# Products of zeros on TensorE in its long waits and ahead of the first single fills of a four-layer attention kernel

### What is the reference?

```python
for i in range(4):                      # x: 4 x 1024 tokens x 128
    xn = layer_norm(x)
    x = x + mha(xn, causal + alibi)     # 16 heads of 8, softmax(q k^T / sqrt(8) + mask) v
    xn = layer_norm(x)
    x = x + (gelu(xn @ ffn1.T) @ ffn2.T)
x = _layernorm(x0 + layer_norm(x))
x = _layernorm(x + ternary_ffn(x))      # 128 -> 512 -> 512 -> 512 -> 128, silu and gelu
x = _layernorm(x + differential_attention(x))
x = _layernorm(x + top1_of_8_experts(x))
```

### What does the change do?

The list of TensorE gets products of zeros, written to PV_BANK, ahead of certain tasks and so ahead of the waits inside them: 14, 3, 5 and 8 f32 products of 128x128 ahead of `turn2` of side 1, `q` of side 1, `q` of side 2 and `turn` of side 14; 16 and 4 bf16 products of 256 columns ahead of the first two `turn_max`; and one such bf16 product ahead of each single fill until the first `values`. Nothing else is changed, the planned order included.

```diff
+ZEROS_BEFORE = {("turn2", 1): 14, ("q", 1): 3, ("q", 2): 5, ("turn", 14): 8}
+SHORT_ZEROS_BEFORE = {("turn_max", 0): 16, ("turn_max", 1): 4}
...
+                def keep_filling(n, cols):
+
+                    for t in range(n):
+                        nc.tensor.matmul(bank(PV_BANK)[:, 0:cols], zeros[0:HROWS, :].bitcast(BF16)[:, 0:P],
+                                         zeros[0:HROWS, :].bitcast(BF16)[:, 0:cols], start=True, stop=True)
...
                 pe.wait_ge(S0["memset"], MEMSETS)
+                started = False
                 for what, *at in plan.order["PE"]:
+                    keep_busy(ZEROS_BEFORE.get((what, *at), 0))
+                    keep_filling(SHORT_ZEROS_BEFORE.get((what, *at), 0), 2 * P)
+                    started = started or what == "values"
+                    if what == "fill" and not started and len(at) == 1:
+                        keep_filling(1, 2 * P)
                     does[what](*at)
```

### Where does the old version spend its time?

How to read it: one execution, slowest core, us unless ns; L and a number is a source line. 1 busy time by engine, 2 the same in 40 slices (tenths; PEclk the granted TensorE clock), 3 DMA queues, 4 the chain that set the end, 5 groups by cost and what they waited for, 6 DMA issues and landing times.

```text
span 787.2 us, 20027 instructions; the slowest of 8 cores (782.7 to 787.2 us)
## 1 busy us (share of the span) xinstructions
PE 740.8 (94%) x7868; PEld 427.1 (54%) x7868; DVE 597.7 (76%) x1491; ACT 552.1 (70%) x1070; POOL 186.7 (24%) x309
## 2 busy tenths in 40 slices
PE   6799999999999999999999999988999999898996
PEld 5455455655555655546565555543553443334996
DVE  5789999999889988878989889822265779990433
ACT  3267878978887889887888897982341477578542
POOL 2213223414414233322421512130110102320000
PEclk8689999999999999999999999999999998999999
DMA  8445212010102110100210110020111120000000
GB/s 177 103 124 171 67 41 83 23 26 6 42 2 62 30 46 3 29 19 19 73 37 12 36 39 2 9 82 7 54 54 61 55 61 2 2 2 2 1 7 7
DMA packets 38556, 33.04 MB, mean 42 GB/s; under 512 B 6976, under 2 KB 33600, under 8 KB 38208
## 3 DMA queue, kind: packets, MB, share of 16 engines
q1 hardware_dynamic: 37600, 30.97, 14.3%
q10 hardware_dynamic: 864, 0.79, 0.4%
HBM read 16.23 MB, written 0.26 MB: 21 GB/s over the span
## 4 chain that ended last, share of the span: by engine, by line
PE 76%; DVE 10%; ACT 8%; issue 6%; POOL 0%; DMA 0%; POOLq 0%; DVEq 0%; ACTq 0%
PE psum L1353 19%; PE psum L1295 11%; PE psum L1308 10%; PE psum L1476 7%; DVE parts L1755 6%; ACT probs L1639 5%; PE psum L1415 4%; PE psum L1407 4%; PE psum L1324 4%; PE psum L1439 2%; PE psum L1378 2%; PE psum L1545 2%; PE psum L1554 2%; PE psum L1466 1%; PE psum L1394 1%
## 5 line engine op out<-in xcount | busy, mean ns | idle before, releaser
L1639 ACT ACTIVATE probs<-psum 128x512 f32<-128x512 f32 (+1 forms) x736 | 375.5, 587 | 93.7 <-PE psum L1308 51.4
L1755 DVE TENSOR_REDUCE parts<-psum 128x4 f32<-128x512 f32 (+1 forms) x704 | 399.4, 617 | 40.6 <-PE psum L1295 29.3
L1353 PE MATMUL psum<-probs,v_aug 128*18 128x256 f32 (+3 forms) x2816 | 192.2, 386 | 9.1 <-ACT probs L1639 7.5
L1295 PE MATMUL psum<-k_buf,q_buf 64*128 64x512 bf16 (+3 forms) x896 | 195.4, 342 | 4.4 <-DVE parts L1755 2.7
L1308 PE MATMUL psum<-q_buf,k_buf 64*128 64x256 bf16 (+3 forms) x1408 | 187.9, 276 | 4.5 <-DVE parts L1755 2.7
L1324 PE MATMUL psum<-eye,later 64*128 64x128 bf16 (+1 forms) x1280 | 118.4, 209 | 0.0
L1295 PEld LDWEIGHTS psum<-k_buf,q_buf 64*128 64x128 bf16 x896 | 61.6, 95 | 93.0 <-issue 34.0
L1353 PEld LDWEIGHTS psum<-probs,v_aug 128*18 128x18 f32 x2816 | 65.2, 97 | 77.1 <-ACT probs L1639 22.6
L1308 PEld LDWEIGHTS psum<-q_buf,k_buf 64*128 64x128 bf16 x1408 | 72.4, 95 | 53.0 <-issue 18.0
L1324 PEld LDWEIGHTS psum<-eye,later 64*128 64x128 bf16 x1280 | 87.5, 96 | 21.1 <-issue 2.4
L1138 POOL CAST max_bf<-neg_max 128x8 bf16<-128x8 f32 (+1 forms) x60 | 11.8, 197 | 240.7 <-DVE neg_max L1765 219.1
(11 more groups left out here) (171 smaller groups left out, 801.9 us busy)
## 6 DMA issues: line engine op xcount, KB each, us to landing
q_buf<-q_part SPq DMA_DIRECT2D x60, 64.0 KB, 2.0
k_buf<-k_part SPq DMA_DIRECT2D x30, 128.0 KB, 2.3
q_buf<-q_part SPq DMA_DIRECT2D x24, 128.0 KB, 2.8
k_buf<-k_part SPq DMA_DIRECT2D x48, 64.0 KB, 2.0
f<-in_layer_f SPq DMA_DIRECT2D x8, 256.0 KB, 3.9
th<-in_tern_h SPq DMA_DIRECT2D x2, 1024.0 KB, 7.6
f<-in_moe_w SPq DMA_DIRECT2D x8, 256.0 KB, 4.4
th<-in_moe_w SPq DMA_DIRECT2D x8, 256.0 KB, 3.3
```

Source lines behind the costliest of these rows:

```text
L1295: mm = nc.tensor.matmul(b[:, col:col + m], queries_of(u)[rows, pair, r * P:(r + 1) * P], k_buf[rows, u.layer % 2, pair, kb * HALF:kb * HAL ...
L1353: mm = nc.tensor.matmul(bank(PV_BANK)[32 * h:32 * h + SUMS, c0:u.W], v_augs[u.layer % 2][:, j, u.team // 2 * TEAM + h, (HD + 1) * u.part:( ...
L1639: nc.scalar.activation(probs[:, at % PROBS, 0:u.seen(i)], b, ACT.Exp).then_inc(A["exp_done"], 1)
L1755: taken = nc.vector.tensor_reduce(parts[:, r, h, c:c + m // P], b[:, col:col + m].rearrange("p (c k) -> p c k", k=P), op=ALU.max, axis=AX.X)
```

### How fast was the old version?

| what | value |
|---|---|
| median of 3 runs | 795.54 us (793.0 to 796.08) |
| the profiled execution | 789.03 us, span of its slowest core (3) 787.2 us |
| busy: PE, DVE, ACT, POOL | 94%, 76%, 70%, 24% |
| chain that ended last | PE 76%, DVE 10%, ACT 8%, issue 6% |
| granted clock, core 3, 14 to 16 us; 16 to 24 us; 24 to 26 us | 0.83; 0.50; 0.61 |
| granted clock, 32 to 34 us; 34 to 46 us; 46 to 48 us | 0.59; 0.50; 0.99 |
| granted clock, 536 to 538 us; 538 to 540 us; 540 to 542 us | 0.89; 0.50; 0.76 |
| `values`, 8 instructions: starting at 42.69 us, at 50.55 us | 1.91 us, 1.05 us |

### Did it help?

About level: a run takes 0.39% less time than it did.

The changed kernel takes 794.28 us (median of 22 runs, 790.07 and up), the kernel before 796.65 us in its 22 runs beside it (795.54 us in the first three). The ratio is 0.9961 with a 95% interval of 0.9948 to 0.9974: 3.1 us less, about 0.4%. The medians of all runs lie 2.4 us apart; the ratio leaves out those runs of either kernel in which the cores of one die were much longer at a lower clock.

What follows compares the result with a forecast made beforehand. The prediction took TensorE to bound most of the kernel. Its terms, 1.9 + 1.8 + 1.4 - 0.3 = 4.8 us, were taken as 4.3 since some may be waited away behind VectorE, giving 791.2 us, range 788 to 795 us.

Steps and rivals of the forecast that it cites:

- Its three gains: Clock kept up at about 15 to 25, 33 to 46 and 538 to 541 us: 1.9, 1.8 and 1.4 us.
- The turn of side 14: At 538 to 541 us, 3 us at half clock with TensorE alone ahead give 1.4 us.
- The first projections: At about 15 to 25 us, projections at full clock would give 3 us; 1.9 us counted.
- I count 1.9 us: Gain at about 15 to 25 us, cut from 3 us because first scores also wait for loads of q and k.
- The second fall: Clock at 0.50 from about 33 to 46 us; keeping it up gains 1.8 us, only from 42.7 us on.
- do 3.6 us shrink by half, 1.8 us: From 42.7 us, values took 1.91 us against 1.05 at full clock and VectorE isn't full: 1.8 us gained.
- The price of the zeros: The added products all fit into waits of TensorE, so their own cost is near nothing, 0.3 us.
- VectorE hides the lower clock: At 38 us VectorE is busy 2.00 of 2 us, so a faster TensorE brings nothing there.
- The strongest way to the other side: Between 34 and 42 us one short zero per single fill isn't enough, clock falls, early lead lost: 795 us.
- Three times its granted clock falls: TensorE's clock falls to 0.50 after long waits: about 15 to 25, 33 to 46 and 538 to 541 us.

### Why was the prediction right in direction and too large in size?

The prediction was 791.2 us, 4.3 us less than before, from 788 to 795 us. Measured were 794.28 us and a ratio of 0.9961 (0.9948 to 0.9974), which is 3.1 us less. It gave 0.53 to a gain of over 0.5%, and the gain stayed at 0.4%. The time lies near the upper end of the range, in part because the kernel before also took 1.1 us more beside it (796.65 us) than in its first three runs. The main cause of the gain is as it was put: TensorE's granted clock stays at 1.00 where it fell to 0.50, at the first projections and at the turn of the last block before the ternary stage. Its three gains, 1.9, 1.8 and 1.4 us, were read from core 3 of one profile, and they are right for a core on which the clock falls as long as there. The mean over the cores is smaller in each. Beside these it missed falls later in the kernel.

- **Main cause, shown.** On the cores whose die kept its clock in the late stages the whole change took the mean span from 785.8 to 783.4 us. With the zeros at the last turn left out it was 785.0 us; with those zeros alone, on another chip, 784.7 against 786.0 us. So the last turn carries 1.3 to 1.6 us and the start (the zeros of the projections and the short ones) about 0.8 us. On the other die of the first of these chips, which was held at a lower clock late and had the slowest core, the whole change took the mean from 799.0 to 795.1 us, and without the zeros at the last turn it was 797.6 us. On the second chip neither the zeros of the projections, nor the short zeros, nor those of the last turn, each alone, shortened the die with the slowest core (793.3, 794.8 and 793.7 us against 793.4). Why not stays open.
- **The turn of side 14: right, on the cores that need it.** The prediction gave it 1.4 us. A core of the kernel before that falls there needs 92.9 to 93.2 us to the differential projections, one that doesn't 91.5; with the zeros every core that isn't held at 0.81 for a time needs 91.5. But only 7 of 12 such cores fell, so the mean was 0.9 us in the profiles. That it is worth somewhat more in the spans fits the kernel with the start mended, where three of four cores fell. In the profile before the four cores that fell there were the four slowest (785.6 to 787.2 us against 782.7 to 784.7).
- **The first projections: mis-sized.** The step that failed is "I count 1.9 us". It was read from core 3, the slowest, which turned its first maxima at 33.34 us and with the whole change at 31.44, so 1.9 us earlier. But five of the eight cores before did so at 31.5 to 32.4 us, because their clock had fallen for a shorter time. With the zeros of the projections alone all cores did so by 31.7 us: 1.0 us on average, from 32.25 to 31.26.
- **The second fall: mis-sized.** The step was "do 3.6 us shrink by half, 1.8 us". On core 3 it held: the stretch from the first turned maxima to the fifth start of `values` went from 19.6 to 17.8 us. But of 24 records of cores without zeros at the start only 11 took about as long (19.4 to 19.7 us). The other 13, on which the lower clock ended sooner, took 18.1 to 18.7 us. The mean shrank from 18.93 to 18.05 us, 0.9 us, in three profiles with one short zero ahead of each single fill. Two zeros per fill kept the clock at 1.00 on every core, and the mean was still 17.97 us, so some 1.0 us, net of the zeros, is all that was to be had here on average; the time was the same too (783.4 us on the undisturbed die).
- **The price of the zeros** was put at 0.3 us. Measured from the first fill to the first turned maxima it is 0.3 us on average: nothing where the sixteen short zeros run at full clock (1.91 us, where 1.7 were reckoned), and up to 1.6 us where the clock falls under them (up to 3.6 us).
- **VectorE hides the lower clock** from 34 to 40 us, as the prediction said: it is busy 6.00 of 6 us at 0.50 as at 1.00.
- **The strongest way to the other side**, a clock that falls all the same at the single fills, happened on six of eight cores. It cost little, as VectorE is full there, and the fifth `values` still began 1.6 us earlier on average (49.8 us against 51.4).
- **"Three times its granted clock falls": too few.** It falls to 0.50 again at waits that no part of the change fills: about 650 to 656 us and 681 to 684 us on core 3 of the kernel before, and near the first of these times on every core of every profile, near the second on all but one, changed or not. Two stretches of core 3 of the kernel before, then one of core 6 of the same kernel run again (length, busy PE, PEld, DVE, ACT, POOL, granted clock, DMA share, GB/s):

```profile
650.00:655.00 5.00, 4.88 (x29) 1.48 (x33) 4.97 (x11) 3.36 (x7) 0.81 (x4) 0.52 0.01 2
680.00:685.00 5.00, 4.79 (x36) 1.60 (x33) 4.16 (x9) 2.69 (x6) 1.09 (x2) 0.66 0.00 0
```

```profile
690.00:700.00 10.00, 9.36 (x87) 3.81 (x88) 8.69 (x20) 7.48 (x17) 0.40 (x2) 0.83 0.01 2
```

In the first VectorE is nearly full (4.97 of 5 us). The fall after 690 us comes on some cores only: from the first differential projection to the first expert product the unchanged kernel took 92.2 and 92.4 us on the two undisturbed cores that had it, and 89.9 to 90.0 us on the ten others. What zeros would bring at these waits no run shows.
- **The last stage.** The lower clock of the last stage, from the first expert product to the end, looked like a price of the change and isn't shown to be one: the unchanged kernel, run again, took 71.7 to 72.1 us there on one die and 66.3 to 66.4 on the other. On the other chip the two dies lay 13.3 us apart with it and 11.7 us with the whole change.

The Trainium skill, "TensorE: Matmul & The Clock Gate", section "What's actually happening", describes a gate with two levels, 1.2 and 2.4 GHz, whose watching runs on by itself and isn't reset by a kernel, so that the moment of a transition varies from run to run. The traces agree: on one program the first fall began between 14 and 18 us, and lasted about 3 us on core 0 and 10 us on core 3.

### What carries over to other kernels?

Products of zero pay where TensorE is alone ahead after its wait (the last turn: 1.4 to 1.7 us on each core that fell) and little where another engine is full at either clock. Whether a core falls in a given wait, and for how long, differs from core to core, so price such a wait from all cores, by the share that falls, and not from the slowest one. Look for falls over the whole span, not only where the clock in a coarse view is lowest. Where die and moment shift the slowest core by 5 to 9 us, look at the spans of the undisturbed cores before you judge a part of a change.

### What did the runs show of the hardware?

- Beside 1.00 and 0.50 a third steady level appears, 0.81, in stretches in which TensorE is busy throughout. In the last stage it holds for all four cores of a die: with the whole change on another chip the ten-microsecond stretches from 750 to 780 us read 0.81 on cores 0 to 3, and die 0 needed 75.2 us for a last stage that takes 66.3 us at 1.00. The Trainium skill, "TensorE: Matmul & The Clock Gate", section "Seeing it yourself", names a peak-current limiter that takes a whole die to 13/16 of the clock once three of its cores run dense products; 13/16 is 0.8125, and the runs agree in the level. That the whole die goes together they show in the last stage only: in the first profile of the whole change cores 6 and 7 read 0.81 from 550 to 555 us and cores 4 and 5, of the same die and as busy (5.00 of 5 us), 1.00.
- That level can be absent on the other die in the same execution of the same code (66.3 us on all its four cores), and it comes with the unchanged kernel as well. Why one die is held and the other not stays open.
- Products of zeros count for TensorE's clock: with two short ones per fill it stayed at 1.00 from 28 to 46 us on all eight cores, where it was 0.50 for most of that time without.
